# Keys and values of four context chunks made during routing and experts instead of in the second cross attention

## The edit

Of batch 0, the keys and values of chunks 0 to 3 (32 steps) are made earlier: step 0 ahead of the routing logits, steps 1 to 3 behind them, steps 4 and 5 behind the counting, steps 6 to 23 (18 of them) on TensorE before the first expert, while rows are scattered, and steps 24 to 31 behind the last expert. They have SBUF tiles of their own, kept from the routing to the end of the attention. The opening has 27 turns, each with an item, and from the fourth turn on one step. The loads of weights and of chunks 0 and 1 are issued in the layer norm before the routing, those of chunks 2 and 3 in the expert stage, and the query weights and chunks 4 and 5 in the layer norm before the queries.

```diff
+HC = 4
+HEAD_STEPS = HC * 8
 class WideTiles:
+    def load_head(self, sp, ctx_t, w_k, w_v):
+        sp.dma_start(self.wk[:], ...).then_inc(self.head_w_in, 16)
+        sp.dma_start(self.wv[:], ...).then_inc(self.head_w_in, 16)
+        for ch in range(2):
+            sp.dma_start(self.ctxT[ch][:], ctx_t[0, ch]).then_inc(self.head_ctx_in[ch], 16)
+    def load_third(self, sp, ctx_t):
+        for ch in range(2, HC):
+            sp.wait_ge(self.head_made, 8 * (ch - 1))
+            sp.dma_start(self.ctxT[ch % 2][:], ctx_t[0, ch]).then_inc(self.head_ctx_in[ch % 2], 16)
+    def make_head(self, pe, i, bank, back):
+        ch, g, values = i // 8, i % 8 // 2, i % 2
+        pe.wait_ge(self.head_w_in, 32)
+        pe.wait_ge(self.head_ctx_in[ch % 2], 16 * (ch // 2 + 1))
+        if i >= back:
+            pe.wait_ge(self.head_kept, i - back + 1)
+        for k in range(KT):
+            for o in range(2):
+                at = g * P + o * 64
+                if values:
+                    mm = pe.matmul(bank[o * 64:(o + 1) * 64, :], self.ctxT[ch % 2][:, k, at:at + 64], self.wv[:, k, :], ...)
+                else:
+                    mm = pe.matmul(bank[o * 64:(o + 1) * 64, :], self.wk[:, k, at:at + 64], self.ctxT[ch % 2][:, k, :], ...)
+        mm.then_inc(self.head_made, 1)
+    def keep_head(self, act, i, bank):
+        act.wait_ge(self.head_made, i + 1)
+        act.activation(to, bank[:], ACT.Copy).then_inc(self.head_kept, 1)
+    def load(self, sp, wq, w_q, ctx_t, w_o, b_o):        # issued in the layer norm before the queries
+        sp.dma_start(wq[:], ...).then_inc(self.wq_in, 16)
+        for ch in range(HC, HC + 2):
+            sp.dma_start(self.ctxT[ch % 2][:], ctx_t[0, ch]).then_inc(self.ctx_in[ch % 2], 16)
...
 def wide_attention(...):
+    made_before = G * HC
+    opening_steps = [step(0, kind, n) for n in range(made_before, INSIDE) for kind in ("keys", "values")]
+    OPEN = ITEMS - 5
+    twice = len(opening_steps) - OPEN
     def opening(n):
-        return n - 1 if n > 0 else None, [step(0, "keys", n), step(0, "values", n)]
+        return n, opening_steps[2 * n:2 * n + 2] if n < twice else opening_steps[max(twice + n, 0):max(twice + n + 1, 0)]
...
         def item_duo(t, q):
-            return trio[(2 * t + 2 + q) % 3]
+            return trio[(2 * t + 2 + q) % 3 if t >= OPEN else q]
         def page(t, i):
+            if t < OPEN:
+                i = (number[opening(t)[1][i]]) % 2
+                return trio[2][:, i * 512:(i + 1) * 512]
...
-            for n in range(INSIDE):
+            done = 0
+            for n in range(OPEN):
                 item, steps = opening(n)
-                if item is not None:
-                    pe.wait_ge(kept, number[steps[0]])
-                    score(n, 0, item, 0)
-                    if item > 0:
-                        pe.wait_ge(reduced, 2 * item - 1)
-                    score(n, 0, item, 1)
-                if n >= 2:
-                    pe.wait_ge(reduced, 2 * (n - 1))
+                if item >= made_before:
+                    pe.wait_ge(kept, number[step(0, "keys", item)] + 1)
+                for q in range(QT):
+                    if n > 0:
+                        pe.wait_ge(reduced, 2 * item - 1 + q)
+                    score(n, 0, item, q)
                 for i, st in enumerate(steps):
+                    if done >= 2:
+                        pe.wait_ge(kept, done - 1)
                     make(n, i, st)
+                    done += 1
+            pe.wait_ge(reduced, 2 * OPEN)
...
+ROUTE_STEPS = 6
+FRONT_STEPS = 18
 def route(...):                                          # TensorE
+            tiles.make_head(pe, 0, head[0], 2)
             pe.wait_ge(w_in, 16)
...
             mm.then_inc(logits, 1)
+            for i in range(1, 4):
+                tiles.make_head(pe, i, head[i % 2], 2)
...
             mm.then_inc(counted, 1)
+            for i in range(4, ROUTE_STEPS):
+                tiles.make_head(pe, i, head[i % 2], 2)
...
 def experts(...):
             for u in range(2):
                 load_weights(0, u)
+            tiles.load_third(sp, ctx_t)
             sp.wait_ge(scattered, 2 * NT * 16)
...
+            for i in range(ROUTE_STEPS, ROUTE_STEPS + FRONT_STEPS):
+                tiles.make_head(pe, i, ps[i % 4], 4)
             last = E // 2 - 1
             turn(0, 0)
+            pe.wait_ge(tiles.head_kept, ROUTE_STEPS + FRONT_STEPS)
             expert(0, 0, None, (0, 1))
...
             outs(last, 1)
+            for i in range(ROUTE_STEPS + FRONT_STEPS, HEAD_STEPS):
+                tiles.make_head(pe, i, ps[i % 4], 4)
```

More of the change, by code:

```diff
@@ L1482, in __init__, with head_sems, rest, sb @@
         self.wk, self.wv = sb("wk", [P, KT, 512]), sb("wv", [P, KT, 512])
+        self.keys, self.value = sb("keysA", [P, 4, HC * CH]), sb("valueA", [P, HC * TPC, 512])
+    def head_sems(self, c, tag):
+        self.head_w_in, self.head_made, self.head_kept = (c.sem(tag + n) for n in ("head_w_in", "head_made", "head_kept"))
+        self.head_ctx_in = [c.sem(f"{tag}head_ctx_in{i}") for i in range(2)]
+    def load_head(self, sp, ctx_t, w_k, w_v):
+        sp.dma_start(self.wk[:], w_k.rearrange("(k p) n -> p k n", p=P)).then_inc(self.head_w_in, 16)
+        sp.dma_start(self.wv[:], w_v.rearrange("(k p) n -> p k n", p=P)).then_inc(self.head_w_in, 16)
+        for ch in range(2):
[14 more added lines that the diff above has]
+                if values:
+                    mm = pe.matmul(bank[o * 64:(o + 1) * 64, :], self.ctxT[ch % 2][:, k, at:at + 64], self.wv[:, k, :],
+                                   start=k == 0, stop=k == KT - 1)
+                else:
+                    mm = pe.matmul(bank[o * 64:(o + 1) * 64, :], self.wk[:, k, at:at + 64], self.ctxT[ch % 2][:, k, :],
+                                   start=k == 0, stop=k == KT - 1)
+        mm.then_inc(self.head_made, 1)
+    def keep_head(self, act, i, bank):
+        ch, g, values = i // 8, i % 8 // 2, i % 2
+        act.wait_ge(self.head_made, i + 1)
+        to = self.value[:, ch * TPC + g, :] if values else self.keys[:, g, ch * CH:(ch + 1) * CH]
+        act.activation(to, bank[:], ACT.Copy).then_inc(self.head_kept, 1)
+    def rest(self, c, s, tag):
+        def sb(n, shape):
+            return s.enter_context(c.nc.sbuf_tensor(tag + n, shape, F32))
         self.wo, self.bo = sb("wo", [P, 4, D]), sb("bo", [1, D])
@@ L1485, in __init__, with wide_queries @@
         self.ctx_in = [c.sem(f"{tag}ctx_in{i}") for i in range(2)]
[L1486 to L1492, removed]
+        self.wq_in, self.wo_in = c.sem(tag + "wq_in"), c.sem(tag + "wo_in")
+    def load(self, sp, wq, w_q, ctx_t, w_o, b_o):
+        sp.dma_start(wq[:], w_q.rearrange("(k p) n -> p k n", p=P)).then_inc(self.wq_in, 16)
+        for ch in range(HC, HC + 2):
+            sp.dma_start(self.ctxT[ch % 2][:], ctx_t[0, ch]).then_inc(self.ctx_in[ch % 2], 16)
         sp.dma_start(self.wo[:], w_o.rearrange("(g p) n -> p g n", p=P)).then_inc(self.wo_in, 16)
         sp.dma_start(self.bo[:], b_o.rearrange("(a n) -> a n", a=1)).then_inc(self.wo_in, 16)
-def wide_queries(c, xnT, w_q, scale, HD, tiles, loads, tag):
+def wide_queries(c, xnT, w, scale, HD, tiles, tag):
     nc = c.nc
     G = HD // P
-    w_loaded, q_ready = c.sem(tag + "w_loaded"), c.sem(tag + "q_ready")
+    q_ready = c.sem(tag + "q_ready")
     with ExitStack() as s:
-        w = s.enter_context(nc.sbuf_tensor(tag + "w", [P, KT, HD], F32))
         ps = [s.enter_context(nc.psum_tensor(f"{tag}ps{i}", [P, 512], F32)) for i in range(8)]
@@ L1506, in wide_queries @@
         halves = N // 512
[L1508 to L1511, removed]
         @block.tensor
         def _(pe):
-            pe.wait_ge(w_loaded, 16)
+            pe.wait_ge(tiles.wq_in, 16)
             for half in range(halves):
@@ L1600, in turn @@
     def turn(b, place):
-        return INSIDE + b * (PRE + TILES) + PRE + place
+        return OPEN + b * (PRE + TILES) + PRE + place
     made, kept = c.sem(tag + "made"), c.sem(tag + "kept")
@@ L1613, in sb @@
             return s.enter_context(nc.sbuf_tensor(tag + n, shape, dt))
-        keys, value = sb("keys", [P, G, S2]), sb("value", [P, TILES, HD])
+        keysB, valueB = sb("keysB", [P, G, (CHUNKS - HC) * CH]), sb("valueB", [P, TILES - HC * TPC, HD])
         slot = [sb(f"slot{i}", [P, 4 * S]) for i in range(2)]
@@ L1634, in page, with keys, value @@
         def page(t, i):
+            if t < OPEN:
+                i = (number[opening(t)[1][i]]) % 2
+                return trio[2][:, i * 512:(i + 1) * 512]
             return step_duo(t)[:, i * 512:(i + 1) * 512]
+        def keys(rows, g, first, n):
+            if first < HC * CH:
+                return tiles.keys[rows, g, first:first + n]
+            return keysB[rows, g, first - HC * CH:first - HC * CH + n]
+        def value(k):
+            return tiles.value[:, k, :] if k < HC * TPC else valueB[:, k - HC * TPC, :]
         def probabilities(b, k, at):
@@ L1642, in _ @@
```

(79 more changed lines are left out.)

## What the kernel has to compute

```python
# L0_ffn: 8 experts, top 2 of each row, capacity 320 rows
probs = softmax(xf @ Wg); top_vals, top_idx = top_k(probs, 2)
buf = zeros((E, C + 1, h)).at[e_flat, l_flat].set(xk)      # scatter of rows to experts
hid = einsum('ech,ehf->ecf', buf[:, :C], W_in); a, g = split(hid, 2)
out_e = einsum('ecf,efh->ech', gelu(a) * g, W_out)
y = (out_pad[e_flat, l_flat] * gates[..., None]).sum(axis=1)   # gather back
...
# L1_xattn: 8 heads of 64, 4096 keys for each batch
q = x @ Wq; k = context @ Wk; v = context @ Wv
scores = einsum('bhnd,bhmd->bhnm', q, k) * 64 ** -0.5
out = einsum('bhnm,bhmd->bhnd', softmax(scores), v) @ Wo + bo
```

## Where the time went without the edit

| what | us |
|---|---|
| median of 3 runs | 2238.13 |
| lowest and highest | 2234.62, 2239.72 |
| profiled execution, its time | 2233.89 |
| profiled execution, its span | 2232.2 |
| TensorE (PE) busy | 1891.0 (85%) |
| VectorE (DVE) busy | 1119.5 (50%) |
| ScalarE (ACT) busy | 916.8 (41%) |
| granted TensorE clock, mean | 0.924 |

### Its profile

How to read it: one execution, slowest core, us unless ns; L and a number is a source line. 1 busy time by engine, 2 the same in 40 slices (tenths; PEclk the granted TensorE clock), 3 DMA queues, 4 the chain that set the end, 5 groups by cost and what they waited for, 6 DMA issues and landing times. The chain is left out here.

```text
span 2232.2 us, 28373 instructions
## 1 busy us (share of the span) xinstructions
PE 1891.0 (85%) x11709; PEld 981.2 (44%) x11710; DVE 1119.5 (50%) x1343; ACT 916.8 (41%) x1208; POOL 73.8 (3%) x84
## 2 busy tenths in 40 slices
PE   6999997562993888999999999999999998984734
PEld 3344444342662322255444444444544444652522
DVE  4755661233112233455554655554755447874467
ACT  2144446121220211165554455553555535652424
POOL 5000000002002000000000000000000000000000
PEclk9899999685996999999999999999999999996856
DMA  5303221104241100000000000000000000000010
GB/s 160 95 10 98 83 86 59 64 13 152 83 159 50 67 19 19 19 10 20 19 10 20 10 11 19 20 10 20 10 10 20 10 10 1 1 1 14 1 38 19
DMA packets 41889, 86.04 MB, mean 39 GB/s; under 512 B 7144, under 2 KB 26219, under 8 KB 40348
## 3 DMA queue, kind: packets, MB, share of 16 engines
q1 hardware_dynamic: 38780, 64.26, 9.4%
q0 software_dynamic: 2976, 19.93, 2.5%
HBM read 66.74 MB, written 12.06 MB: 35 GB/s over the span
## 5 line engine op out<-in xcount | busy, mean ns | idle before, releaser
L1918 DVE TENSOR_TENSOR a_acc<-a_acc,a_slot 128x1024 f32<-128x1024 f32 x216 | 261.5, 1221 | 351.5 <-ACT a_slot L1833 351.4
L1856 DVE TENSOR_REDUCE a_best_c<-a_duo 128x2 f32<-128x1024 f32 x256 | 301.0, 1220 | 185.0 <-PE a_duo L1688 185.0
L1688 PE MATMUL a_duo<-a_keys,a_query 64*128 64x512 f32 x1024 | 245.1, 598 | 32.0 <-ACT a_value L1795 21.7
L1698 PE MATMUL a_duo<-a_query,a_keys 64*128 64x256 f32 x2048 | 256.0, 389 | 6.1 <-DVE a_duo L1909 5.2
L1842 ACT ACTIVATE a_duo<-a_shift 128x1024 f32<-128x1024 f32 x202 | 207.9, 1029 | 126.2 <-DVE a_best_c L1856 118.1
L1833 ACT ACTIVATE a_slot<-a_duo 128x1024 f32<-128x1024 f32 x224 | 217.1, 1021 | 71.2 <-PE a_duo L1698 71.2
L1660 PE MATMUL a_duo<-a_ctxT,a_wk 128*64 128x512 f32 x1024 | 242.0, 596 | 1.1 <-PEq L1502 1.1
L1665 PE MATMUL a_duo<-a_wv,a_ctxT 128*64 128x512 f32 x1024 | 240.4, 592 | 0.0
L1698 PEld LDWEIGHTS a_duo<-a_query,a_keys 64*128 64x128 f32 x2048 | 187.2, 186 | 109.2 <-issue 83.5
L1712 PE MATMUL a_out<-a_slot,a_value 128*64 128x256 f32 x1792 | 218.7, 386 | 5.3 <-ACT a_slot L1833 5.3
L1450 DVE TENSOR_REDUCE b_best<-b_duo 128x2 f32<-128x1024 f32 x128 | 151.1, 1220 | 123.4 <-PE b_duo L1277 123.2
(11 more groups left out here) (343 smaller groups left out, 1645.8 us busy)
## 6 DMA issues: line engine op xcount, KB each, us to landing
a_ctxT<-ctx_t_in SPq DMA_DIRECT2D x32, 512.0 KB, 3.2
b_lead<-ctx_in POOLq DMA_DIRECT2D x8, 1536.0 KB, 7.0
e_win<-L_ffn_W_in_in SPq DMA_DIRECT2D x8, 1024.0 KB, 6.1
b_ctxT<-ctx_t_in SPq DMA_DIRECT2D x8, 512.0 KB, 6.0
b_kp<-b_ku SPq DMA_DIRECT2D x64, 64.0 KB, 2.5
e_wout<-L_ffn_W_out_in SPq DMA_DIRECT2D x8, 512.0 KB, 6.9
b_lead<-mask_1x1xSxS_fk_in POOLq DMA_DIRECT2D x2, 1536.0 KB, 7.4
inputs<-r_zero SPq DMA_DIRECT2D x1, 2560.0 KB, 7.5
```

Of the source, the lines that this page charges most:

```text
L1688: mm = pe.matmul(item_duo(t, q)[:, o * CH:(o + 1) * CH], query[rows, g, b * S + q * P:b * S + (q + 1) * P], keys[rows, g, ch * CH:(ch + 1) ...
L1698: mm = pe.matmul(set_duo(turn(b, k), at)[:, o * 512 + i * S:o * 512 + (i + 1) * S], keys[rows, g, k * P:(k + 1) * P], query[rows, g, b * S ...
L1856: dve.tensor_reduce(best_c[:, ch, first + q:first + q + 5:4], item_duo(t, q)[:].rearrange("p (o n) -> p o n", o=2), AX.X, ALU.max).then_in ...
L1918: dve.tensor_tensor(acc[:, at, :], acc[:, at, :], probabilities(b, k, at), ALU.add).then_inc(summed, 1)
```

## Expected

The prediction took TensorE to set the pace of the opening. It summed -83 us there, -4 for the query weights and +7 net for the early steps to -80, giving 2158 us, range 2146 to 2172.

## On the chip

Faster: a run takes 3.2% less time than it did.

| what | before | after |
|---|---|---|
| median, us | 2238.93 | 2166.79 |
| lowest and highest, us | 2234.62, 2244.84 | 2162.31, 2171.34 |
| ratio to before (95% interval) | | 0.9681 (0.966 to 0.9702) |
| span of the profiled execution, us | 2232.2 | 2163.8 |

The medians differ by 72.1 us, 3.2%. The forecast was 2158 us with a range of 2146 to 2172.

The account below looks back on a forecast made before the run.

Parts of the forecast that it names:

- TensorE sets the pace of the opening: Opening: TensorE paces 26 turns of 6.27 us, including a 0.70 us wait for ScalarE's copy in every turn.
- The forecast's way to a slower kernel: Opening: TensorE, without gaps, gets only the lower clock, 24 turns take 6.8 us; about 2280 us, slower given 0.03.
- Turns of an item alone: Opening: three turns have an item without a step, paced by VectorE at about 2.4 us each.
- Item 1 was to come 8 us sooner: Start of the opening: item 1 comes 8 us sooner, as four steps and two waits ahead of it fall away.
- 24 x 3.4 us: Opening: 24 turns with an item and one step take about 3.4 us each on TensorE, covering the reduction.
- The query weights were to save 4.41 us: Before the queries: loading their weights during the layer norm saves the 4.41 us wait.
- The net cost of the early steps: Routing and expert stages: the 32 steps made early cost about 7 us net, after the experts' gain.
- The step ahead of the routing logits: Routing: step 0 delays the logits by 2 to 3 us.
- The three steps behind the logits: Routing: steps 1 to 3 take 5.1 us where TensorE had idled 4.75.
- 34 and a last copy: Before the first expert: steps 4 to 23 take 34 us in 28.60 idle, plus the last copy: 6 us too long.
- the experts gain 2 to 3 us from a clock that is up: First experts: they start with a warm clock, 0.87 over their first stretch before, worth 2 to 3 us.
- the last eight steps hide behind the gather: Behind the last expert: the last eight steps are hidden by the gather.

## Afterwards

### Why the prediction was right in its direction, and which of its terms missed

The main cause of the measured 72 us is the opening of the second cross attention. There TensorE works in turns: it scores an item (one chunk of keys against 256 queries) and makes steps (the keys or values of one group). From the attention's first matmul to the scores of item 27 the opening took 173.68 us before and 99.34 after, 74.3 us less, because 32 of its 56 steps are made elsewhere and no item but the last waits any more for ScalarE's copy of the step just made. All other stretches that the change touches sum to +0.8 us.

- That TensorE sets the pace of the opening, and would without the waits, held: from 764.11 to 853.15 us of the trace after, the turns of an item and a step, it was busy 88.99 of 89.04 us, at a granted clock of 1.00, its higher level (2.4 GHz). The forecast's way to a slower kernel, a lower clock in the denser opening, did not occur.
- That both halves of the change count held. With the PSUM banks and the wait changed alone, and no step moved, the kernel took 2220.79 us against 2239.59; the moved steps brought the other 54 us. With the steps moved and each item waiting again for the last copy it took 2180.34, against 2166.79 for the whole change.
- Turns of an item alone were put at 2.4 us, and took 2.46. Item 1 was to come 8 us sooner; it came 2.45 us after the attention's first matmul instead of 10.61.
- The term that was mis-sized is the other turns. The prediction took "24 x 3.4 us", a step at 1.7 us and an item at the low end of its 1.7 to 1.9. They took 3.78 us, so 24 of them cost 9 us more, and the opening gave 74 us instead of the 83 forecast (the prediction's own terms, 163 - 87 + 8, make 84). The 1.7 had been read where a step follows a step. In the opening each step follows an item and each item a step, and a change between the two forms of matmul (scoring has 64 rows in and 128 columns out, making 128 rows in and 64 columns out) costs 0.17 us. With the scores made in the form of the steps, the turn took 3.44 us and the kernel 2159.28 us. The trace of before had shown one of the two changes: an item started at 760.10 us, and the step behind it 1.91 us later, without idle time of TensorE but with a late weight load:

```profile
762.01 0.20 PEld L1660 LDWEIGHTS a_duo<-a_ctxT,a_wk 128*64 128x64 f32 x4 [0.76 <-issue]
762.01 1.94 PE L1660 MATMUL a_duo<-a_ctxT,a_wk 128*64 128x512 f32 x8
```

An item at 1.9 us would have accounted for 5 of the missing 9 us. The other change, from a step to an item, could not be read there, as the wait of 0.70 us for the copy stood in it.

- The query weights were to save 4.41 us; the stretch up to the queries shrank by 3.82. The queries themselves ran 1.77 us shorter, at a granted clock of 1.00 from their start (0.66 over their first stretch before), but that was not foreseen and is not the change's for certain: in the kernel with the copy's wait put back, their matmuls again started at 0.67 and took 15.65 us, as before (15.59). That part is luck.
- The net cost of the early steps was put at 7 us (its terms make about 6.4) and came to about 6 (0.20 + 2.77 + 5.63 - 2.48), but by parts that missed both ways. The step ahead of the routing logits was to delay them by 2 to 3 us. It ran while their weights were still being loaded, for which TensorE had idled 2.56 us before, so the logits' matmuls started 2.10 us after that load's issue instead of 1.66, only 0.44 us later. And the logits were there 2.4 us sooner (5.87 us after the issue instead of 8.29), because the 32 matmuls ran at a granted clock of 1.00 in 3.74 us, where they had taken 6.59 at 0.50 to 0.60. In the two other kernels with that step they took 3.74 and 3.86 us, in the one without it 6.87.
- The three steps behind the logits then took 7.0 us, not 5.1, and the two behind the counting 5.4, not 3.4, as the granted clock lay at 0.60 to 0.78 in four of these five. From the counting's end to the first expert it was 37.4 us, where 34 and a last copy had been forecast.
- That the experts gain 2 to 3 us from a clock that is up held: their work up to the transposes of the next rows took 9.33 us at a granted clock of 1.00, against 12.08 at 0.67, and 9.33 again in the two other kernels with early steps, 12.07 in the one without. The whole expert stretch shrank by 2.48 us, which would not show it alone, as in the kernel with the banks alone, whose expert stage is that of before, it took 136.26 us instead of 133.69. That the last eight steps hide behind the gather held too (+0.28).

So the time came out 8.8 us above the forecast, about what the turns alone cost; that the other misses nearly cancel is luck.

### What to carry to other kernels

Size a term from rows in which the same kinds of work follow each other as they will after the change; a duration read between equals leaves out what the seam costs. Work that does not depend on the stage it stands in can move into an idle stretch of its engine, and pays even when it overruns that stretch a little: here 32 steps moved at a net cost of about 6 us and, with the banks already freed, took 54 us off the kernel. Before moving work, look at which buffers tie an engine to the last copy: giving the items banks of their own was worth 19 us with nothing moved.

### What the runs showed of the hardware

At a granted clock of 1.00, a change between 64 x 128 and 128 x 64 matmul tiles cost 0.17 us each time: a turn with two changes took 3.78 us, one with as many matmuls and no change 3.44. It shows only as a later weight load (0.76 to 0.81 us after the last one instead of 0.23 to 0.29), not as idle time of PE.

And TensorE's clock fell while it was busy. Behind 32 logits matmuls of 8 columns, which filled 3.66 of 3.66 us at a granted clock of 1.00, the next two steps got 0.66 and 0.68; behind the counting, again of 8 columns and without a gap, the next two got 0.60 and 0.78. These are means of its two levels, 2.4 and 1.2 GHz: in the first of these steps the weight loads start 0.48 us apart, then 0.85. In the two other kernels with these steps it fell as well, to 0.76 and 0.78 over the three steps behind the logits and to 0.68 and 0.73 over the two behind the counting. No run separates what made it fall.
